# Source look-ups with the one-hot as weight, and a flow split that VectorE starts from PSUM

## The chip, the cores and the metric

The kernel runs on 1 core of one Trainium2 chip. The metric is the device time in microseconds; 0.2% of it, 20 us, is about what a measurement can tell from no change.

## What is computed

Four graph layers over 12500 nodes with 32 features and 400000 edges, sorted by destination. Only the first one (an edge layer with two small networks) is changed. With `h` the normalised node features:

```python
x_past = x[past]
x_future = x[future]
fwd_in = jnp.concatenate([x_future, x_past, edge_attr], axis=1)
flow_fwd = _mlp(fwd_in, W1f, b1f, W2f, b2f)
fwd_agg = jax.ops.segment_sum(flow_fwd, future, num_segments=x.shape[0])
bwd_in = jnp.concatenate([x_past, x_future, edge_attr], axis=1)
flow_bwd = _mlp(bwd_in, W1b, b1b, W2b, b2b)
bwd_agg = jax.ops.segment_sum(flow_bwd, past, num_segments=x.shape[0])
```

`_mlp` is relu(relu(h W1 + b1) W2 + b2). `past` is the source of an edge, `future` its destination. The three later layers are weighted or plain sums over the same edges.

## The kernel before, in words

The edge stage walks over 49 spans of the sorted edges. In a span the edges have been scattered, by the 128-node block of their source, into 98 cells of 128 edges (`records` in HBM, `rec` in SBUF: 32 destination features, 16 edge attributes, weight, source, destination, 51 numbers in all). The 98 cells are worked in 25 units (`UNIT` = 4 cells, the last has 2). One loop iteration holds four spans.

TensorE, per unit u (`period`, all in this order): `first_layer(u)` (L1059, both networks' first layers at once, 512 edges); `gather(u+1)`: four transposes (L1047) put the records into `p_tall`, then twelve bf16 matmuls (L1051; 4 cells, the features split into 3 bf16 parts) look up the source features, with the features `hp` as weight and the one-hot `src_hot` as moving operand, and put them below; in a chunk unit the ranking (L1014, L1007) and near-row matmuls (L1030) of a later span's chunk; `second_layer(u)`: a bias matmul (L1065) and four f32 products with the hidden layer as weight (L1068, two records each), into `p_flow`; `add_up(u-1)`: per cell the counts (L1086), backward sums (L1090) and forward sums (L1091).

A *chunk* is 5 tiles of edges that are being sorted into the cells of the next spans. Units 0, 2, 4, ..., 24 handle one each (at 14 and 24 alike, at 13 only a remainder), so chunk units and plain units alternate, but unit 24 and the next span's unit 0 are both chunk units.

ScalarE, per unit: `activate(u)` (L892, relu of the hidden layer), `copy_tall(u+1)` (L898, `p_tall` to SBUF), chunk copies (L904, L914), `copy_flow(u)` (L923 relu of the flow to bf16 `parts`, L924 the same in f32 to `flow`), `copy_counts(u-1)` (L932, two).

VectorE, per unit: `add_bwd(u-2)` (L818, L819, L822); the flow is split into three bf16 pieces: `left` = flow - first piece (L802), second piece = cast of `left` (L805), third = `left` - second (L808); the one-hots `src_hot` (L768, for u+2), `from_hot` (L777) and the destination comparison (L787, in `parts`); in unit 17 the `indices` of the next span (L752 to L759), for which `turn` (L1036) waits on TensorE; in chunk units `place` (L733 to L741) and `owners` (L717, L725).

Each engine works its own list in order. What crosses engines goes by semaphores: TensorE's `second_layer(u)` waits until `copy_flow(u-1)` has read `p_flow` (`a_flow`), and `add_up(u-1)` until the third piece is written (`v_split`).

Of the kernel before, what the change touches and what calls it, by code (L numbers as in the profile page):

```python
# [7 lines left out]
BF16 = mybir.dt.bfloat16  # L8
# [6 lines left out]
P = 128  # L15
# [26 lines left out]
TALL = 3 * D  # L42
BWD = ALL + 1
TAILED = WINDOW - MAIN + BWD
SIDES = ALL + 2
PLACE = WINDOW + 2 * SIDES
SPLIT = ALL + 1
ROW_BUFFERS = 5
LOOP = 4


def build(nc, a, out, n_nodes, n_edges):
# [12 lines left out]
    CELLS = P * NB  # L65
    ROOM = (P + CHUNK) * NB
# [18 lines left out]
    src_rows = dram("src_rows", [SPANS, NB, P], BF16)  # L85
    meta = dram("meta", [SPANS, P, 2 * NB])
# [13 lines left out]
    with ctx:  # L100
# [160 lines left out]
        with ExitStack() as c:  # L261
            hp = sb("hp", [P, NB, ALL], BF16, c=c)
            bins = sb("bins", [P, NT, 2], BF16, c=c)
            empty = sb("empty", [P, 1, TURN * REC], c=c)
            compare = sb("compare", [P, NC], c=c)
            middle = sb("middle", [P, NC], c=c)
            block_at = sb("block_at", [P, NB], c=c)
            spot = sb("spot", [P, NT], c=c)
            w_stack = sb("w_stack", [TALL, P], c=c)
# [5 lines left out]
            with ExitStack() as t:  # L275
# [10 lines left out]
                block_i = sb("block_i", [P, NB], I32, c=t)  # L286
# [6 lines left out]
                with nc.Block() as block:  # L293
                    @block.sync
                    def _(sp):
# [7 lines left out]
                        sp.wait_ge(s_const, 3)  # L303
                        w1f, w1b = a["L0_gnn_W1f"], a["L0_gnn_W1b"]
                        for n, (d_rows, s_rows, w1) in enumerate(((slice(0, D), slice(D, 2 * D), w1f), (slice(D, 2 * D), slice(0, D), w1b))):
                            cols = slice(n * H, (n + 1) * H)
                            sp.dma_start(w_stack[0:D, cols], w1[d_rows]).then_inc(s_w, DMA)
                            sp.dma_start(w_stack[D:D + DE, cols], w1[2 * D:2 * D + DE]).then_inc(s_w, DMA)
                            sp.dma_start(w_stack[2 * D:3 * D, cols], w1[s_rows]).then_inc(s_w, DMA)
# [13 lines left out]
                    @block.gpsimd  # L323
                    def _(pool):
                        nc.gpsimd.iota(span_i[:, :], pattern=[[1, SPANS]], base=0, channel_multiplier=0).then_inc(made, 1)
                        nc.gpsimd.iota(block_i[:, :], pattern=[[P, NB]], base=0, channel_multiplier=0).then_inc(made, 1)
# [9 lines left out]
                    def _(dve):  # L336
                        nc.vector.memset(xb[:, FULL_BLOCKS, :], 0.0).then_inc(x_zero, 1)
                        nc.vector.memset(w_stack[:, :], 0.0).then_inc(s_const, 1)
# [13 lines left out]
                        if NB > BLOCKS:  # L352
# [12 lines left out]
                        step(nc.vector.tensor_copy(spot[:, 0:HEAD], bins[:, 0:HEAD, 0]))  # L365
                        step(nc.vector.tensor_tensor(spot[:, HEAD:NT].rearrange("p (s t) -> p s t", t=SPAN_TILES),
                                                     bins[:, HEAD:NT, 0].rearrange("p (s t) -> p s t", t=SPAN_TILES),
                                                     span_at[:, 1:SPANS].unsqueeze(2).to_broadcast(by_span), ALU.add))
                        in_chunks = bins[:, :, 0].rearrange("p (n t) -> p n t", t=CHUNK)
                        spots = spot[:, :].rearrange("p (n t) -> p n t", t=CHUNK)  # L370
                        for t in range(1, CHUNK):
                            for e in range(t):
                                twin = same_bin[e % 2][:, :]
                                step(nc.vector.tensor_tensor(twin, in_chunks[:, :, t], in_chunks[:, :, e], ALU.is_equal))
                                step(nc.vector.scalar_tensor_tensor(out=spots[:, :, t], in0=twin, scalar=float(NB), in1=spots[:, :, t], op0=ALU.mult, op1=ALU.add))
# [22 lines left out]
            rec = [sb(f"rec{k}", [P, NB, REC], c=c) for k in range(2)]  # L398
# [10 lines left out]
            src_at = [sb(f"src_at{k}", [P, NB, 2], BF16, c=c) for k in range(2)]  # L409
            info = [sb(f"info{k}", [P, 2 * NB], c=c) for k in range(2)]  # L410
            row_t = sb("row_t", [NB, P], BF16, c=c)
            src_row = [sb(f"src_row{r}", [P, WIDE], BF16, c=c) for r in range(ROW_BUFFERS)]
            src_hot = [sb(f"src_hot{q}", [P, WIDE], BF16, c=c) for q in range(2)]
            tall = [sb(f"tall{q}", [TALL, WIDE], c=c) for q in range(2)]
            hidden = [sb(f"hidden{q}", [P, WIDE], c=c) for q in range(2)]
            flow = [sb(f"flow{q}", [P, UNIT, 2, D], c=c) for q in range(2)]
            left = sb("left", [P, UNIT, 2, D], c=c)
# [16 lines left out]
            backward, forward = slice(WINDOW, WINDOW + ALL), slice(WINDOW + SIDES, WINDOW + SIDES + ALL)  # L434
            tailed = slice(MAIN, WINDOW + BWD)

            (s_tall, s_hidden, s_flow, s_summed, s_counted, s_behind, s_level, s_near, s_turned, s_node) = (
                sem(f"pe_{n}", c) for n in ("tall", "hidden", "flow", "summed", "counted", "behind", "level", "near", "turned", "node"))
            (a_tall, a_hidden, a_flow, a_counted, a_taken, a_held, a_near, a_turned, a_wide, a_node) = (
                sem(f"act_{n}", c) for n in ("tall", "hidden", "flow", "counted", "taken", "held", "near", "turned", "wide", "node"))  # L440
# [12 lines left out]
            LAPS = LOOP * SPAN  # L453

# [99 lines left out]
            with nc.Block() as block:  # L554
                @block.sync
                def _(sp):
                    def fill(z):
                        sp.dma_start(cells_of(z).rearrange("(p n r) c -> p n (r c)", p=P, r=TURN),
                                     empty[:, :, :].to_broadcast([P, NB // TURN, TURN * REC])).then_inc(d_fill[z.k], DMA)
# [23 lines left out]
                    def load_rec(z):  # L583
                        sp.dma_start(rec[z.k][:, :, :], cells_of(z).rearrange("(p b) c -> p b c", p=P)).then_inc(d_rec[z.k], DMA)
# [124 lines left out]
                def _(dve):  # L709
# [17 lines left out]
                    def place(z, m):  # L727
# [10 lines left out]
                        nc.vector.tensor_scalar(slot[:, :], rank[:, :], float(P - 1), float(NB), ALU.min, ALU.mult).then_inc(v_rank, 1)  # L738
# [8 lines left out]
                    def indices(z):  # L747

                        reach(dve, d_rec[z.k], z.h * DMA + DMA)
                        ints = rec[z.k].ap().bitcast(I32)  # L750
                        pairs = [P, NB, 2]
                        nc.vector.tensor_tensor(src_at[z.k][:, :, :], ints[:, :, AT_SRC].unsqueeze(2).to_broadcast(pairs),  # L752
                                                block_at[:, :].unsqueeze(2).to_broadcast(pairs), ALU.subtract).then_inc(v_at, 1)
# [1369 lines left out]
```

## Time and profile before

| | before |
|---|---|
| median of 3 runs | 10134.78 us (10134.54 to 10141.66) |
| profiled execution, time / span | 10141.44 / 10139.5 us |
| TensorE matmuls busy | 8899.7 us (88%) |
| VectorE busy | 6825.0 us (67%) |
| ScalarE busy | 4308.2 us (42%) |
| GpSimd busy | 3191.3 us (31%) |

Some 200 us of set-up are followed by the edge stage, which ends near 6170 us. The three later layers fill the rest. The page's sums mix these stages, so the stretch from 1000 to 5500 us, about 37 spans of nothing but the edge stage, is the one to read. PE is TensorE's matmuls and PEld its weight loads, DVE is VectorE, ACT ScalarE, POOL GpSimd. In a row of the order of time, the first number is the start in us, the second how long the instruction (or the run of alike ones, x4) took; brackets give the idle time before it and what ended it. Matmuls overlap one another, so a group's length is more than the distance to the next group.

### The profile page before, as it was taken

How to read it: one execution, taken by the hardware profiler on the slowest of the kernel's cores; microseconds unless marked ns; L12 is line 12 of the kernel's file. 1: busy time of each engine (PE TensorE's matmuls, PEld its weight loads, DVE VectorE, ACT ScalarE, POOL GpSimd, SP SyncE). 2: the span in 40 equal slices, each digit the busy share in tenths (PEclk: the TensorE clock that was granted, in tenths of full speed). 3: DMA queues.
4: the chain of work that ended last, by engine and by line, in shares of the span. 5: the costliest groups of instructions: out<-in, count | busy, mean ns of one | idle time of the engine just before them, and what ended most of it. 6: DMA issues, size and time to landing. Idle time of an engine off the chain costs nothing. (4 is left out here: it accounts for less than half of the span.)

```text
span 10139.5 us, 289984 instructions
## 1 busy us (share of the span) xinstructions
PE 8899.7 (88%) x92591; PEld 7364.1 (73%) x92591; DVE 6825.0 (67%) x17282; ACT 4308.2 (42%) x9686; POOL 3191.3 (31%) x3133
## 2 busy tenths in 40 slices
PE   1999999999999999999999995577777599698797
PEld 1777777777777777777777773466666599697697
DVE  6888888888888888888888873699999400200100
ACT  1666666666666666666666662122222100000000
POOL 1555555555555555555555540000000000000000
PEclk9999999999999999999999996699999899898799
DMA  5665666555556656555656651233333488685586
GB/s 153 166 165 162 164 165 170 159 163 162 163 162 164 171 161 164 162 165 166 168 160 165 165 132 46 79 113 112 114 110 115 143 294 280 213 294 192 169 294 236
DMA packets 1179051, 1698.66 MB, mean 168 GB/s; under 512 B 397455, under 2 KB 869247, under 8 KB 1168896
## 3 DMA queue, kind: packets, MB, share of 16 engines
q1 hardware_dynamic: 940410, 1469.86, 49.5%
q10 hardware_dynamic: 137410, 132.55, 4.2%
q0 software_dynamic: 100000, 81.80, 2.7%
q8 instruction: 532, 8.72, 0.4%
q14 instruction: 699, 5.73, 0.2%
HBM read 1269.53 MB, written 414.13 MB: 166 GB/s over the span
## 5 line engine op out<-in xcount | busy, mean ns | idle before, releaser
L692 POOL DMA_INDIRECT records<-raw,to_row x3125 | 3190.3, 1021 | 2789.1 <-DVE to_row L741 1924.7
L1091 PE MATMUL p_fwd<-parts 128*96 128x272 bf16 x4802 | 1335.9, 279 | 0.0
L1068 PE MATMUL p_flow<-w,hidden 128*128 128x64 f32 x9604 | 1335.3, 282 | 0.4 <-ACT hidden L892 0.4
L932 ACT ACTIVATE counted<-p_count 128x512 fp8e4<-128x512 f32 x2401 | 1324.0, 614 | 10.5 <-issue 6.7
L1086 PE MATMUL p_count<-parts,from_hot 128*128 128x256 bf16 x4802 | 1312.0, 273 | 7.6 <-DVE parts L808 7.6
L1059 PE MATMUL p_hidden<-tall,w_stack 96*128 96x512 f32 (+1 forms) x2450 | 1257.0, 594 | 38.1 <-issue 37.4
L1068 PEld LDWEIGHTS p_flow<-w,hidden 128*128 128x128 f32 x9604 | 1167.0, 191 | 145.4 <-issue 1.3
L818 DVE TENSOR_TENSOR total<-p_bwd,total 128x388 f32<-128x388 f32 x1225 | 672.9, 549 | 799.9 <-PE p_fwd L1091 722.2
L1047 PEld LDWEIGHTS p_tall<-identity,rec 128*51 128x51 f32 x4802 | 571.6, 126 | 666.1 <-issue 660.1
L1090 PE MATMUL p_bwd<-parts,from_hot 128*128 128x113 bf16 x4802 | 1030.8, 215 | 0.0
L1051 PE MATMUL p_tall<-src_hot,hp 128*32 128x128 bf16 x14406 | 1025.5, 221 | 4.7 <-DVE src_hot L768 4.7
L898 ACT ACTIVATE tall<-p_tall 96x512 f32<-96x512 f32 x1225 | 716.2, 585 | 643.8 <-PE p_tall L1051 634.6
L1051 PEld LDWEIGHTS p_tall<-src_hot,hp 128*32 128x32 bf16 x14406 | 810.5, 97 | 232.1 <-issue 226.4
L892 ACT ACTIVATE hidden<-p_hidden,b 128x512 f32<-128x512 f32 x1225 | 832.5, 680 | 299.9 <-PE p_hidden L1059 244.5
L787 DVE TENSOR_TENSOR parts<-offset_b,info 128x1088 bf16<-128x1088 bf16 x1225 | 865.7, 707 | 0.0
L1829 PE MATMUL l_p_got<-l_hp,l_src_hot 128*128 128x32 bf16 x14406 | 418.8, 177 | 460.1 <-DVE l_src_hot L1717 459.8
L1829 PEld LDWEIGHTS l_p_got<-l_hp,l_src_hot 128*128 128x128 bf16 x14406 | 386.2, 96 | 545.5 <-DVE l_src_hot L1717 370.5
L1047 PE MATMUL p_tall<-identity,rec 128*51 128x128 f32 x4802 | 736.1, 275 | 0.5 <-ACT row_t L938 0.5
L1723 DVE TENSOR_TENSOR l_to_hot<-offset_b,l_info 128x3808 bf16<-128x3808 bf16 x343 | 728.2, 2123 | 0.0
L1841 PE MATMUL l_p_sum<-l_to_hot,l_parts 128*96 128x272 bf16 x4802 | 674.0, 296 | 15.5 <-ACT l_wide L1805 12.7
L1996 PE MATMUL l3a_p_wide<-l3a_piece,l3a_parts 128*97 128x272 fp8e4 x4802 | 569.0, 280 | 95.0 <-DVE l3a_parts L192 95.0
L1996 PE MATMUL l_p_wide<-l_piece,l_parts 128*97 128x272 fp8e4 x4802 | 569.3, 280 | 83.7 <-DVE l_parts L192 83.7
(220 smaller groups left out, 14473.8 us busy)
## 6 DMA issues: line engine op xcount, KB each, us to landing
dst_row<-in_dst SPq DMA_DIRECT2D x625, 320.0 KB
l_piece<-counts SPq DMA_DIRECT2D x343, 476.0 KB
l3a_piece<-counts SPq DMA_DIRECT2D x343, 476.0 KB, 4.4
l3b_piece<-counts SPq DMA_DIRECT2D x343, 476.0 KB, 4.4
counts<-counted SPq DMA_DIRECT2D x1176, 136.0 KB
l_src_row<-src_rows SPq DMA_DIRECT2D x343, 448.0 KB, 4.0
src_row<-src_rows SPq DMA_DIRECT2D x1176, 128.0 KB
rec<-records SPq DMA_DIRECT2D x49, 2499.0 KB, 9.7
```

The lines of the kernel that those rows point to most:

```text
L692: nc.gpsimd.indirect_dma_start(out=records[z.k], out_offset=bass.IndirectOffsetOnAxis(ap=to_row[z.k][:, m, t:t + 1], axis=0), in_=raw[r][: ...
L787: nc.vector.tensor_tensor(parts[q][:, 0:cells_in(u), 0:WINDOW].rearrange("p b (n w) -> p b n w", w=2), offset_b[:, :].rearrange("p (n w) - ...
L892: nc.scalar.activation(hidden[q][:, 0:width], p_hidden[:, 0:width], ACT.Relu, bias=b1[:, 0:1]).then_inc(a_hidden, 1)
L932: nc.scalar.activation(counted[r][:, 2 * n:2 * n + 2, 0:MAIN], p_count[n][:, :].rearrange("p (b w) -> p b w", b=2), ACT.Copy, saturate=Tru ...
L1047: nc.tensor.transpose(p_tall[0:REC, i * P:(i + 1) * P], rec[z.k][:, u * UNIT + i, :], identity[:, :])
L1051: last = nc.tensor.matmul(p_tall[2 * D:3 * D, i * P:(i + 1) * P], hp[:, u * UNIT + i, n * D:(n + 1) * D], src_hot[q][:, i * P:(i + 1) * P] ...
L1059: nc.tensor.matmul(p_hidden[:, 0:width], w_stack[:, :], tall[q][:, 0:width], start=True, stop=True).then_inc(s_hidden, 1)
L1068: last = nc.tensor.matmul(p_flow[:, i * 2 * D:(i + 1) * 2 * D], hidden[q][:, i * P:(i + 1) * P], w2[:, :], start=False, stop=i == cells_in ...
L1086: counting = nc.tensor.matmul(p_count[i // 2][:, (i % 2) * MAIN:(i % 2 + 1) * MAIN], from_hot[q][:, i, :], parts[q][:, i, 0:MAIN], start=T ...
L1090: nc.tensor.matmul(p_bwd[:, i * TAILED:(i + 1) * TAILED], from_hot[q][:, i, :], parts[q][:, i, tailed], start=True, stop=True)
L1091: last = nc.tensor.matmul(p_fwd[0:ALL, 0:WINDOW], parts[q][:, i, forward], parts[q][:, i, 0:WINDOW], start=u == 0 and i == 0, stop=u == UN ...
L1996: last = nc.tensor.matmul(p_wide[k][0:SPLIT, 0:WINDOW], parts[:, q * PIECE + b, :], piece[q][:, b, :], start=q == 0 and b == 0, stop=q == ...
```

## The change

Four things change together.

- The look-ups are turned round: `src_hot` is the weight (128 columns) and `hp` the moving operand (32 columns). The result has edges on the partitions. It goes to `p_tall[:, 0:128]`, from there ScalarE copies it (`copy_src`, new) into `rec`, in front of the cell's record, and the transposes then take source features and record in one go (80 rows instead of 51). `look_up(u+2)` stands behind `second_layer(u)`; before, the look-ups for u+1 stood in `gather(u+1)`.
- VectorE's first split step is max(flow, 0) - first piece straight from `p_flow`. ScalarE's second relu and the tile `flow` are gone, and ScalarE casts the second piece (`mid`, new). `p_flow` is free for the next unit once VectorE has read it (`v_left` instead of `a_flow`).
- VectorE's order in a unit: the first split step comes first, the last one behind `from_hots`.
- For this, records lie so that the same places of four cells are a stride apart (`rec` is 4 x (32 + 25 x 51)), 100 cells instead of 98 are filled and read, set-up computes the new places, and `parts` has both flow sides at an equal distance (736 columns instead of 468).

```diff
@@ set-up, VectorE: where a record goes
-                        step(nc.vector.tensor_copy(spot[:, 0:HEAD], bins[:, 0:HEAD, 0]))
-                        step(nc.vector.tensor_tensor(spot[:, HEAD:NT].rearrange("p (s t) -> p s t", t=SPAN_TILES),
...
+                        step(nc.vector.tensor_scalar(spot[:, :], src_i[:, :], float(UNITS), None, ALU.mult))
+                        step(nc.vector.tensor_single_scalar(src_i[:, :], src_i[:, :], UNIT.bit_length() - 1, ALU.arith_shift_right))
+                        step(nc.vector.tensor_copy(away[:, :], src_i[:, :]))
+                        step(nc.vector.scalar_tensor_tensor(out=spot[:, :], in0=away[:, :], scalar=float(1 - SLOTS), in1=spot[:, :], op0=ALU.mult, op1=ALU.add))
@@ load_rec
-                        sp.dma_start(rec[z.k][:, :, :], cells_of(z).rearrange("(p b) c -> p b c", p=P)).then_inc(d_rec[z.k], DMA)
+                        sp.dma_start(rec[z.k][:, :, D:D + UNITS * REC], cells_of(z).rearrange("(p i u) c -> p i (u c)", p=P, i=UNIT)).then_inc(d_rec[z.k], DMA)
@@ VectorE, split
-                            nc.vector.tensor_tensor(left[:, cells, :, :], flow[q][:, cells, :, :], piece(q, u, 0), ALU.subtract).then_inc(v_left, 1)
-                        elif n == 1:
-                            reach(dve, v_left, j * 2 + 1)
-                            nc.vector.tensor_copy(piece(q, u, 1), left[:, cells, :, :]).then_inc(v_left, 1)
+                            flows = p_flow[:, 0:cells_in(u) * 2 * D].rearrange("p (b f) -> p b f", f=D)
+                            nc.vector.scalar_tensor_tensor(out=left[:, cells, :], in0=flows, scalar=0.0, in1=piece(q, u, 0),
+                                                           op0=ALU.max, op1=ALU.subtract).then_inc(v_left, 1)
                         else:
-                            reach(dve, v_left, j * 2 + 2)
+                            reach(dve, a_mid, j + 1)
@@ ScalarE
+                    def copy_src(z, u):
+                        here = cells_in(u)
+                        reach(act, v_at, z.s * 3 + 3)
+                        reach(act, s_looked, z.s * UNITS + (u + 1))
+                        nc.scalar.activation(rec[z.k][:, 0:here, u * REC:u * REC + D], p_tall[:, 0:here * D].rearrange("p (b f) -> p b f", f=D),
+                                             ACT.Copy).then_inc(a_src, 1)
...
-                        nc.scalar.activation(flow[q][:, 0:here, :, :], flows, ACT.Relu).then_inc(a_flow, 1)
+                        nc.scalar.activation(sides(q, u)[:, :, 0:D], flows, ACT.Relu).then_inc(a_flow, 1)
+
+                    def mid(z, u):
+                        q = (z.k + u) % 2
+                        j = z.s * UNITS + u
+                        here = cells_in(u)
+                        reach(act, v_left, j + 1)
+                        nc.scalar.activation(sides(q, u)[:, :, D:2 * D], left[:, 0:2 * here, :], ACT.Copy).then_inc(a_mid, 1)
@@ TensorE
+                    def look_up(z, u):
...
+                        reach(pe, v_hot, j + 1)
+                        reach(pe, a_tall, j)
+                        for i in range(cells_in(u)):
+                            for n in range(PARTS):
+                                last = nc.tensor.matmul(p_tall[:, i * D:(i + 1) * D], src_hot[q][:, i * P:(i + 1) * P],
+                                                        hp[:, u * UNIT + i, n * D:(n + 1) * D], start=n == 0, stop=n == PARTS - 1)
+                        last.then_inc(s_looked, 1)
...
-                        reach(pe, a_tall, j)
+                        reach(pe, a_src, j + 1)
...
-                        reach(pe, a_flow, j)
+                        reach(pe, v_left, j)
```

TensorE in a chunk unit in the middle of a span, before, from one first layer to the first counts of `add_up`:

```order
L1059 MATMUL p_hidden<-tall,w_stack 128x512
L1047 MATMUL p_tall<-identity,rec 51x128 x4
L1051 MATMUL p_tall<-src_hot,hp 32x128 x12
L1014 MATMUL p_rank<-own,level 128x98 x5
L1007 MATMUL p_rank<-own,behind 128x98 x5
L1030 MATMUL p_flow<-near,near_hot 128x32 x5
L1065 MATMUL p_flow<-b,ones 128x256
L1068 MATMUL p_flow<-w,hidden 128x64 x4
L1086 MATMUL p_count<-parts,from_hot 128x256
```

The same place now:

```order
L1090 MATMUL p_hidden<-tall,w_stack 128x512
L1083 MATMUL p_tall<-identity,rec 80x128 x4
L1039 MATMUL p_rank<-own,level 128x98 x5
L1032 MATMUL p_rank<-own,behind 128x98 x5
L1055 MATMUL p_flow<-near,near_hot 128x32 x5
L1096 MATMUL p_flow<-b,ones 128x256
L1099 MATMUL p_flow<-w,hidden 128x64 x4
L1071 MATMUL p_tall<-hp,src_hot 128x32 x12
L1117 MATMUL p_count<-parts,from_hot 128x256
```

The look-ups moved from behind the transposes to behind the second layer, and their shape turned from 32x128 to 128x32.

VectorE in the same unit, before, from the backward sums (`total`) to the start of the chunk's work (`ranked`):

```order
L818 TENSOR_TENSOR total<-p_bwd,total 128x388
L819 TENSOR_TENSOR most<-p_bwd,most 128x4
L822 CAST counted<-p_bwd 128x4x16
L802 TENSOR_TENSOR left<-flow,parts 128x256
L768 TENSOR_SCALAR src_hot<-src_row,row_id 128x512
L805 CAST parts<-left 128x4x2x32
L808 TENSOR_TENSOR parts<-left,parts 128x4x2x32
L777 TENSOR_TENSOR from_hot<-column_b,src_at 128x512
L787 TENSOR_TENSOR parts<-offset_b,info 128x4x272
L733 TENSOR_TENSOR ranked<-taken,own 128x490
```

And now:

```order
L810 SCALAR_TENSOR_TENSOR left<-p_flow,parts 128x256
L824 TENSOR_TENSOR total<-p_bwd,total 128x388
L825 TENSOR_TENSOR most<-p_bwd,most 128x4
L828 CAST counted<-p_bwd 128x4x16
L775 TENSOR_SCALAR src_hot<-src_row,row_id 128x512
L784 TENSOR_TENSOR from_hot<-column_b,src_at 128x512
L814 TENSOR_TENSOR parts<-left,parts 128x8x32
L794 TENSOR_TENSOR parts<-offset_b,info 128x4x272
L738 TENSOR_TENSOR ranked<-taken,own 128x490
```

The cast is gone, `left` is first, and the third piece stands behind `from_hot`, directly ahead of the long comparison.

ScalarE in the same unit, now, with what each waits for:

```order
L895 ACTIVATE hidden<-p_hidden,b 128x512 [waits pe_hidden]
L901 ACTIVATE tall<-p_tall 80x512 [waits pe_tall]
L940 ACTIVATE parts<-left 128x8x32 [waits dve_left]
L914 ACTIVATE taken<-p_rank 128x98 [waits pe_behind,dve_rank]
L924 ACTIVATE raw<-p_flow 128x5x32 [waits d_raw0,pe_flow]
L933 ACTIVATE parts<-p_flow 128x8x32 [waits dve_split]
L907 ACTIVATE rec<-p_tall 128x4x32 [waits pe_looked,dve_at]
L948 ACTIVATE counted<-p_count 128x2x256 [waits pe_counted] x2
```

New are the middle piece (L940), directly behind the tall copy, and the copy of the looked-up rows (L907), behind the flow; gone is the second relu.

## Rows read from the trace of the kernel before

**Rows 1.** Stretches 1000-5500: us, busy PE/PEld/DVE/ACT/POOL, clock, DMA share, GB/s
```profile
1000.00:5500.00 4500.00, 4408.76 (x42867) 3409.68 (x42866) 3756.30 (x11375) 2867.22 (x6611) 2452.52 (x2401) 0.99 0.60 164
```

**Rows 2.** Order of time, TensorE: start, us, what; [idle before]
```profile
3013.69 1.02 PE L1059 MATMUL p_hidden<-tall,w_stack 96*128 96x512 f32 x2
...
3014.55 0.60 PE L1047 MATMUL p_tall<-identity,rec 128*51 128x128 f32 x4
...
3015.08 0.84 PE L1051 MATMUL p_tall<-src_hot,hp 128*32 128x128 bf16 x12
...
3015.85 0.28 PE L1065 MATMUL p_flow<-b,ones 3*128 3x256 bf16 x1
...
3016.06 1.10 PE L1068 MATMUL p_flow<-w,hidden 128*128 128x64 f32 x8
...
3017.00 0.27 PE L1086 MATMUL p_count<-parts,from_hot 128*128 128x256 bf16 x1
...
3018.11 1.02 PE L1059 MATMUL p_hidden<-tall,w_stack 96*128 96x512 f32 x2
...
3020.95 0.28 PE L1065 MATMUL p_flow<-b,ones 3*128 3x256 bf16 x1
```

**Rows 3.** Order of time, VectorE, the same two units
```profile
3014.20 0.55 DVE L818 TENSOR_TENSOR total<-p_bwd,total 128x388 f32<-128x388 f32 x1
...
3014.87 0.41 DVE L802 TENSOR_TENSOR left<-flow,parts 128x256 f32<-128x256 f32 x1
...
3015.20 0.34 DVE L768 TENSOR_SCALAR src_hot<-src_row,row_id 128x512 bf16<-128x512 bf16 x1
3015.46 0.28 DVE L805 CAST parts<-left 128x256 bf16<-128x256 f32 x1
...
3016.46 0.72 DVE L787 TENSOR_TENSOR parts<-offset_b,info 128x1088 bf16<-128x1088 bf16 x1
...
3018.40 0.56 DVE L818 TENSOR_TENSOR total<-p_bwd,total 128x388 f32<-128x388 f32 x1 [1.23 <-PE p_fwd L1091]
...
3019.93 0.43 DVE L808 TENSOR_TENSOR parts<-left,parts 128x256 bf16<-128x256 f32 x1
...
3020.28 0.42 DVE L777 TENSOR_TENSOR from_hot<-column_b,src_at 128x512 bf16<-128x512 bf16 x1
...
3020.61 0.72 DVE L787 TENSOR_TENSOR parts<-offset_b,info 128x1088 bf16<-128x1088 bf16 x1
...
3021.24 0.41 DVE L733 TENSOR_TENSOR ranked<-taken,own 128x490 bf16<-128x490 bf16 x1
...
3023.64 0.55 DVE L818 TENSOR_TENSOR total<-p_bwd,total 128x388 f32<-128x388 f32 x1
```

**Rows 4.** Order of time, ScalarE: same units, and the next layer
```profile
3017.20 0.39 ACT L923 ACTIVATE parts<-p_flow 128x256 bf16<-128x256 f32 x1 [0.65 <-PE p_flow L1068]
...
3017.75 1.09 ACT L932 ACTIVATE counted<-p_count 128x512 fp8e4<-128x512 f32 x2
...
3019.17 0.69 ACT L892 ACTIVATE hidden<-p_hidden,b 128x512 f32<-128x512 f32 x1 [0.33 <-PE p_hidden L1059]
...
7202.98 0.58 ACT L1795 ACTIVATE l_parts<-l_msg 128x448 bf16<-128x448 f32 x1 [0.55 <-DVE l_msg L1734]
```

**Rows 5.** Order of time, next layer's look-ups on TensorE
```profile
7202.47 1.11 PEld L1829 LDWEIGHTS l_p_got<-l_hp,l_src_hot 128*128 128x128 bf16 x42 [1.21 <-DVE l_src_hot L1717]
7202.48 1.22 PE L1829 MATMUL l_p_got<-l_hp,l_src_hot 128*128 128x32 bf16 x42 [0.94 <-DVE l_src_hot L1717]
```

**Rows 6.** Waits, 1000 to 5500: us in total, times, longest
```profile
PE p_flow L1036 <- DVE src_at L752: 58.4, 37, 1.6
```

**Rows 7.** Order of time, VectorE, set-up
```profile
104.97 1.79 DVE L362 TENSOR_SCALAR src_i<-src_i 128x3125 int32<-128x3125 int32 x1
...
113.70 3.41 DVE L366 TENSOR_TENSOR spot<-bins,span_at 128x3120 f32<-128x3120 bf16 x1
```

**Rows 8.** Order of time, TensorE, first layer at a loop's end
```profile
3275.33 2.07 PE L1059 MATMUL p_hidden<-tall,w_stack 96*128 96x512 f32 x2 [4.36 <-issue]
```

More of the change, by code:

```diff
@@ L64, in build @@
     EVACS = -(-NB // 2)
-    CELLS = P * NB
-    ROOM = (P + CHUNK) * NB
+    SLOTS = UNITS * UNIT
+    CELLS = P * SLOTS
+    ROOM = (P + CHUNK) * SLOTS
     ROWS = -(-(n_nodes + WINDOW) // P) * P
@@ L433, in build @@
             at_near = UNIT * 2 * D
-            backward, forward = slice(WINDOW, WINDOW + ALL), slice(WINDOW + SIDES, WINDOW + SIDES + ALL)
+            forward = slice(PLACE - ALL, PLACE)
             tailed = slice(MAIN, WINDOW + BWD)
[L437 to L440, printed above, removed]
+            (s_tall, s_hidden, s_flow, s_summed, s_counted, s_behind, s_level, s_near, s_turned, s_node, s_looked) = (
+                sem(f"pe_{n}", c) for n in ("tall", "hidden", "flow", "summed", "counted", "behind", "level", "near", "turned", "node", "looked"))
+            (a_tall, a_hidden, a_flow, a_counted, a_taken, a_held, a_near, a_turned, a_wide, a_node, a_src, a_mid) = (
+                sem(f"act_{n}", c) for n in ("tall", "hidden", "flow", "counted", "taken", "held", "near", "turned", "wide", "node", "src", "mid"))
             (v_init, v_hot, v_from, v_to, v_split, v_left, v_total, v_own, v_near, v_to_row, v_rank, v_full, v_at, v_new) = (
@@ L835, in period @@
                         for u in range(UNITS):
+                            if u >= 1 or not z.first:
+                                split(*ago(z, u - 1), 0)
                             if u >= 2 or not z.first:
@@ L839, in period @@
                                 add_old(z.before())
-                            if u >= 1 or not z.first:
-                                split(*ago(z, u - 1), 0)
                             if u + 2 < UNITS:
@@ L879, in _ @@
                     final = Span(LAST)
+                    split(final, UNITS - 1, 0)
                     add_bwd(final, UNITS - 2)
-                    for n in range(3):
-                        split(final, UNITS - 1, n)
+                    split(final, UNITS - 1, 1)
                     add_bwd(final, UNITS - 1)
@@ L963, in period @@
                                 copy_tall(after, 0)
+                            if u >= 1 or not z.first:
+                                mid(*ago(z, u - 1))
                             for which, m in z.chunks_at(u):
@@ L977, in period @@
                             copy_flow(z, u)
+                            if u + 2 < UNITS:
+                                copy_src(z, u + 2)
+                            elif not z.last:
+                                copy_src(after, u + 2 - UNITS)
                             if u >= 1 or not z.first:
```

136 lines of the change are left out of this document (70 added, 66 removed).

## The prediction, made before the result was known

> **What bounds the kernel now.** I read the stretches first. Between 1000 and 5500 us, deep in the edge stage, TensorE is busy 4408.8 of 4500 us at a granted clock of 0.99, VectorE 3756.3, ScalarE 2867.2 [rows 1]. So TensorE sets the pace and VectorE is second with 83%. The order of time shows how. A unit without a chunk ("plain") goes from one first layer to the next in 4.42 us (3013.69 to 3018.11), one with a chunk ("chunk unit") in 5.09: up to the bias matmul it takes 2.84 us (18.11 to 20.95) where the plain one takes 2.16, and the rest is alike [rows 2]. Units alternate, save that a span begins and ends with a chunk unit and has a half unit last, so a pair costs 9.51 us. VectorE needs 2.40 us for a chunk alone (21.24 to 23.64) and runs into the plain unit, where it recovers and then waits (1.23 us) [rows 3]. That lag costs nothing now, because nothing that TensorE needs early comes from VectorE. This is what the reader should keep in mind.
>
> Below, t is the time from the start of a unit's first layer.
>
> **The look-ups on TensorE.** Twelve matmuls with 32 weight columns and 128 moving columns take 0.77 us with the gap behind them (15.08 to 15.85) [rows 2]. They become twelve with 128 weight columns and 32 moving ones. The layer after this stage already does exactly that: 42 such loads lie in 1.11 us and 42 matmuls in 1.22 us, about 26 ns apart [rows 5]. 12 x 0.026 = 0.31, and with the same gap of 0.1 us 0.40 us: 0.37 less per unit. The transposes have 80 weight columns instead of 51, but are paced by their 128 moving columns (four in 0.53) [rows 2]: nothing. A row of f32 loads bounds the look-up from above: eight of them with 128 columns need 0.94 us [rows 2], 0.12 each.
>
> The Trainium skill, "TensorE: Matmul & The Clock Gate", section "LDWEIGHTS", gives a load as its columns over 1.2 GHz, which is 107 ns for 128 columns and speaks against the swap. Its section "Back-to-back issue gap" has a floor of about 25 ns per small matmul. By the first rule the twelve would take 1.3 us, by the second 0.30. Rows 5 side with the second.
>
> If TensorE alone counted, a chunk unit would take 5.09 - 0.37 = 4.72. The plain unit can't follow fully. Its look-ups stood between the transposes and the second layer and covered ScalarE's hidden activation: that starts at t = 1.06 (18.11 to 19.17) and lasts 0.69 [rows 2, 4]. The look-ups now stand behind the second layer, so this can't start before 1.06 + 0.69 + 0.05 = 1.80, and the unit takes 1.80 + 0.94 + 0.40 + 1.11 (17.00 to 18.11) = 4.25 instead of 4.05.
>
> **The split, and who waits for it.** VectorE loses a cast (0.28), and its difference now reads PSUM. That operation isn't in the trace: the lower bound is the same difference from SBUF, 0.41 (pitch 0.33, 14.87 to 15.20), the upper the 388-wide add from PSUM, 0.55 (pitch at most 0.48) [rows 3]. I take 0.42 and pitch 0.33, as 256 elements are nearer to the first. ScalarE loses the second relu and gains a 256-wide copy (the middle) and a 128-wide one (looked-up rows). The middle lies between 0.38 (256 wide from PSUM, as the 0.39 here) and 0.58 (448 wide from SBUF) [rows 4]; I take 0.40. ScalarE's sum stays near 3.4 us per unit, under the pace.
>
> Three waits are new. TensorE's bias matmul waits for VectorE's difference of the unit before, which is queued behind all of that unit's chunk work; behind it on TensorE stand the second layer, the look-ups and the sums. VectorE's last difference waits for ScalarE's middle, with the 272-wide comparison and the chunk work queued behind. ScalarE's middle stands behind the tall copy. Worked through a chunk unit:
> hidden 1.06; tall copy 0.56 later, at 1.62 (two evictions take 1.09 together, so they start some 0.5 apart, and the hidden one is the longest at 0.69) [rows 4]; middle 0.47 later, 2.09 to 2.49; VectorE's last difference at 2.54, although it could start at 0.29 + 0.67 + 0.26 + 0.33 = 1.55: it idles 1.0 us. Comparison 0.35 later, 2.89; chunk work 0.63 later, 3.52; done 2.40 later, 5.92 [rows 3]. The difference for the plain unit then runs from 5.92 to 6.34, so the bias matmul, 4.72 + 1.40 = 6.12 by TensorE, goes at 6.39 and the second layer at 6.60 instead of 4.72 + 1.80 = 6.52. VectorE goes on: add-up 6.25, source rows 0.67 later 6.92, one-hot 7.18, last difference 7.51 to 7.94 (0.43) [rows 3]. TensorE's sums, ready at 6.60 + 0.94 + 0.40 = 7.94, wait to 7.99 and end the pair at 9.10.
> So the pair gives 9.51 - 9.10 = 0.41, not the 0.74 of the matmuls, and its chain runs through ScalarE and VectorE.
>
> **The span of 25 units.** Nine pairs x -0.41 = -3.7. The pair with the index work: the turn matmul waited 1.6 us for VectorE's indices [rows 6], which stand behind the comparison; that moves from t = 2.77 (16.46) [rows 3] to 7.51 + 0.35 - 4.72 = 3.14, and the look-ups, hidden in that wait before, now follow it: +0.36 + 0.40 in the plain unit, -0.37 in the chunk unit, +0.4. The pair before the half unit was short by half a gather (0.55), and the chain of 9.10 knows no half: 8.96 to 9.10, +0.1. Units 24, 0 and 1: two chunk units in a row leave VectorE late at unit 1's bias (t = 2.2 instead of 1.4), so 3 x -0.37 + 0.8 leaves about -0.2 (an estimate). Sum -3.4 per span, x 49 = -165.
> Set-up: three more passes at 1.79 and one at 3.41 over the 3125 tiles, all on VectorE's serial chain [rows 7], with slightly larger fills about +10. Total -155. The profiled execution's own time is 10141.4 (span 10139.5), 6.7 above the median of the runs, which is less than a thousandth: it should become 9986, and the median 10134.8 - 155 = 9980.
>
> **Rivals.**
> (A) The middle comes in time, and TensorE is the bound nearly everywhere: a pair takes 4.72 + 4.25 = 8.97, unit 1 isn't late and the index wait doesn't grow. For it: ScalarE's steps need only be 0.1 us quicker in each pair. Against: the order on ScalarE is fixed, and the tall copy can't start before 1.5. 2.4 us more per span x 49: about 9860. Chance 0.18.
> (B) The clock. The turn wait grows from 1.6 to 2.8 us. With waits of 1.6 the clock is 0.99 [rows 1]; after one of 4.4 us at the loop's end the first layer takes 2.07 instead of 1.02 [rows 8], the lower of the two levels. That unit cost some 2.2 us more; 48 times, +105: 10085. For it: 2.8 lies between the two waits. Against: nearer to the one that harmed nothing. 0.10.
> (C) The other side: the chain through the middle is longer than the pair was. The difference from PSUM at its upper bound adds 0.15 and the middle at 0.58 adds 0.18 to every pair, since neither has cover on the chain. The pair then gains 0.08, the index pair and the one before the half unit lose 0.7 and 0.5, the span gains nothing: 49 x 0.6 + 10 on top, about 10170. It decides from +0.28 us per pair. Against: both row neighbours are wider than the new operations. 0.12.
> (D) The look-ups load at full price, at the f32 row's 0.12 per load: 1.4 us, a pair 1.3 us longer, 12 x 1.3 x 49 = +760, some 10900. Rows 5 are this very shape. 0.02. The skill's "LDWEIGHTS" rule above is what it rests on.
> That the swap isn't done as said is excluded by the order of instructions.
>
> **The numbers.** Forecast 0.53, own range 9930 to 10040. A 0.18, B 0.10, C 0.12, D 0.02, and 0.05 for a chain between forecast and C that leaves no difference. A measurement here tells 0.2% (20 us) from no change. Faster: 0.53 + 0.18 + 0.10 = 0.81. Same 0.05. Slower 0.12 + 0.02 = 0.14. The range takes in A and B and leaves out C, D and the rest (0.19): 9850 to 10110.
>
> **What would show it.** Twelve look-ups within 0.4 us behind the second layer. Chunk units near 4.7 and plain ones near 4.4. VectorE idle about 1 us in a chunk unit before its last difference, put down to ScalarE's middle; the plain unit's bias matmul put down to VectorE's difference. The turn wait near 2.8 us, and the clock still near 0.99. I am wrong if the plain units are at 4.25 or less (A), if the first layer often takes 2 us (B), if the new difference takes over 0.5 or the middle over 0.5 (C), or if the landing of the records, now in 512 rows of 5.1 KB instead of 128 of 20 KB, holds VectorE up.

## The result, and the profile after

The changed kernel takes 10204.39 us (median of 4 runs, 10199.03 to 10209.3) against 10134.66 us (10134.33 to 10141.66): the ratio is 1.0069, with an interval of 1.0055 to 1.0082. It is slower by 70 us, where 155 less was forecast. The profiled execution took 10209.3, its span 10207.4.

The stretch of [rows 1] in the kernel after, with the same columns:

```profile
1000.00:5500.00 4500.00, 4076.84 (x42310) 3171.43 (x42308) 3487.71 (x10304) 3044.08 (x7433) 2454.62 (x2367) 0.96 0.60 163
```

TensorE was busy 4409 us here and is now busy 4077. Its clock is 0.96 instead of 0.99. So TensorE has less to do and waits more. It waits for this (waits of that stretch: us in total, times, longest; before, the only one for another engine of this size was [rows 6]):

```profile
PE p_flow L1096 <- DVE left L810: 209.9, 363, 1.2
PE p_flow L1061 <- DVE src_at L758: 108.4, 36, 3.2
PE p_flow L1129 <- DVE left L810: 30.4, 28, 1.3
...
PE p_count L1117 <- DVE parts L814: 12.2, 43, 0.4
```

One pair of units (a chunk unit, then a plain unit) in order of time, TensorE (before: [rows 2]):

```profile
3003.15 1.02 PE L1090 MATMUL p_hidden<-tall,w_stack 80*128 80x512 f32 x2
...
3005.12 0.28 PE L1096 MATMUL p_flow<-b,ones 3*128 3x256 bf16 x1
3005.32 1.10 PE L1099 MATMUL p_flow<-w,hidden 128*128 128x64 f32 x8
3006.26 0.45 PE L1071 MATMUL p_tall<-hp,src_hot 128*128 128x32 bf16 x12
3006.57 0.27 PE L1117 MATMUL p_count<-parts,from_hot 128*128 128x256 bf16 x1
...
3007.67 1.02 PE L1090 MATMUL p_hidden<-tall,w_stack 80*128 80x512 f32 x2
...
3009.66 0.26 PE L1096 MATMUL p_flow<-b,ones 3*128 3x256 bf16 x1 [0.53 <-DVE left L810]
3009.86 1.10 PE L1099 MATMUL p_flow<-w,hidden 128*128 128x64 f32 x8
3010.80 0.46 PE L1071 MATMUL p_tall<-hp,src_hot 128*128 128x32 bf16 x12
3011.34 0.28 PE L1117 MATMUL p_count<-parts,from_hot 128*128 128x256 bf16 x1
...
3012.45 1.02 PE L1090 MATMUL p_hidden<-tall,w_stack 80*128 80x512 f32 x2
```

The same pair on VectorE (before: [rows 3]), and ScalarE's middle piece:

```profile
3005.72 0.42 DVE L814 TENSOR_TENSOR parts<-left,parts 128x256 bf16<-128x256 f32 x1 [0.92 <-ACT parts L940]
...
3009.10 0.42 DVE L810 SCALAR_TENSOR_TENSOR left<-p_flow,parts 128x256 f32<-128x256 f32 x1
...
3010.70 0.41 DVE L814 TENSOR_TENSOR parts<-left,parts 128x256 bf16<-128x256 f32 x1
...
3004.80 0.58 ACT L901 ACTIVATE tall<-p_tall 80x512 f32<-80x512 f32 x1
3005.28 0.41 ACT L940 ACTIVATE parts<-left 128x256 bf16<-128x256 f32 x1
```

The chain of the prediction is there (t counts from the first layer at 3003.15): the tall copy at t = 1.65, the middle at 2.13 to 2.54, VectorE idle for 0.92, its last difference at 2.57. The next unit's difference runs from 5.95 to 6.37, the bias matmul after it, the last difference of the plain unit from 7.55 to 7.96. The look-ups take 0.31 us to the counts where nothing holds them (6.26 to 6.57). A pair takes 9.30 us, 0.21 less than before; 0.41 was forecast.

The turn unit, TensorE, and then the clock around it (windows: us, busy PE/PEld/DVE/ACT/POOL, clock, DMA share, GB/s):

```profile
3035.57 1.03 PE L1090 MATMUL p_hidden<-tall,w_stack 80*128 80x512 f32 x2
...
3039.99 0.26 PE L1061 MATMUL p_flow<-identity_b,src_at 128*100 128x128 bf16 x1 [2.95 <-DVE src_at L758]
...
3040.39 1.85 PE L1099 MATMUL p_flow<-w,hidden 128*128 128x64 f32 x8
...
3044.24 1.02 PE L1090 MATMUL p_hidden<-tall,w_stack 80*128 80x512 f32 x2
```

```profile
3040.00:3042.00 2.00, 2.00 (x10) 1.81 (x11) 0.51 (x2) 0.00 (x0) 1.70 (x2) 0.64 0.72 157
3042.00:3044.00 2.00, 2.00 (x24) 1.58 (x24) 0.42 (x1) 1.30 (x4) 0.99 (x2) 0.51 0.97 164
3044.00:3046.00 2.00, 2.00 (x21) 1.42 (x20) 1.35 (x5) 1.31 (x4) 0.00 (x0) 1.00 0.34 94
```

After a wait of 2.95 us the work behind it runs at the lower level (0.5 of 2.4 GHz) for over 3 us. The unit takes 8.67 us. The same happens around the half unit, for which the forecast had only an estimate. The lines are unit 23's bias matmul, unit 24's first layer, unit 1's node matmuls (`node`, which gather the sums of the span before, ahead of unit 1's bias), and windows of the clock behind unit 23:

```profile
3069.34 0.26 PE L1096 MATMUL p_flow<-b,ones 3*128 3x256 bf16 x1 [0.90 <-DVE left L810]
...
3072.93 1.06 PE L1090 MATMUL p_hidden<-tall,w_stack 80*128 80x256 f32 x2
...
3084.22 0.65 PE L1129 MATMUL p_flow<-gather_parts,wide 96*68 96x32 f32 x8 [1.08 <-DVE left L810]
```

```profile
3070.00:3072.00 2.00, 1.91 (x25) 1.62 (x25) 1.76 (x5) 0.71 (x3) 1.59 (x2) 0.82 0.33 101
3072.00:3074.00 2.00, 2.00 (x11) 1.45 (x10) 0.74 (x4) 1.06 (x2) 1.50 (x2) 0.50 0.29 43
3074.00:3076.00 2.00, 2.00 (x25) 1.79 (x24) 0.69 (x4) 1.51 (x4) 1.01 (x1) 0.83 0.88 172
```

How often it happens, counted over the stretch from 1000 to 5500 us: behind the turn wait (2.95 to 3.2 us) the clock fell in all 36 spans, behind unit 23's wait (0.90 in most) in 17 of 36, behind unit 1's (1.08 in most) in 15 of 28. The kernel before had it too, behind 8 of its 37 turn waits, though all of them are 1.6 us long. One of the eight:

```profile
2875.17 0.26 PE L1036 MATMUL p_flow<-identity_b,src_at 128*98 128x128 bf16 x1 [1.58 <-DVE src_at L752]
```

```profile
2877.00:2879.00 2.00, 2.00 (x11) 1.26 (x10) 0.59 (x3) 1.77 (x5) 0.96 (x1) 0.53 0.61 153
```

One span by its units (each from one hidden activation to the next, us; 25 units from 3036.63 after, 25 units from 3024.26 before), and beside it the mean difference over the 47 spans between the first and the last:

| units | before | after | difference | mean difference | forecast |
|---|---|---|---|---|---|
| 2-12, 13-16, 19-22 | 90.84 | 88.59 | -2.25 | -2.61 | -3.7 |
| 17, 18 (turn, and the chunk unit behind) | 11.35 | 13.18 | +1.83 | +1.92 | +0.4 |
| 23, 24, 0, 1 | 17.60 | 20.16 | +2.56 | +2.10 | -0.1 |
| sum | 119.79 | 121.93 | +2.14 | +1.41 | -3.4 |

The span shown is one of those in which the clock fell behind unit 23, and one of its plain units is slower than the others, so it loses more than the mean. Over the whole stage the last forward sum moved by 70.5 us, the first layer of all by 8.4 (set-up; +10 was forecast), which leaves 62.1 / 49 = 1.3 per span. The later layers are as they were.

### The profile page after: what moved, and what is told of

It reads as the page before. It is cut to its first block and busy times, and to the rows that moved or that the text cites. A ratio compares the mean times of both kernels' runs of the same rounds, so it can differ in the third digit from the quotient of the medians.

```text
span 10207.4 us, 289160 instructions
## 1 busy us (share of the span) xinstructions
PE 8522.9 (83%) x92591; PEld 7095.7 (70%) x92591; DVE 6540.2 (64%) x16058; ACT 4599.9 (45%) x10911; POOL 3268.0 (32%) x3133
## 5 line engine op out<-in xcount | busy, mean ns | idle before, releaser
L697 POOL DMA_INDIRECT records<-raw,to_row x3125 | 3267.1, 1045 | 2791.4 <-DVE to_row L746 1948.0
L948 ACT ACTIVATE counted<-p_count 128x512 fp8e4<-128x512 f32 x2401 | 1383.6, 597 | 321.8 <-PE p_count L1117 284.1
L1117 PE MATMUL p_count<-parts,from_hot 128*128 128x256 bf16 x4802 | 1358.7, 283 | 54.1 <-DVE parts L814 16.4
L1090 PE MATMUL p_hidden<-tall,w_stack 80*128 80x512 f32 (+1 forms) x2450 | 1289.5, 609 | 32.8 <-issue 32.8
L1083 PEld LDWEIGHTS p_tall<-identity,rec 128*80 128x80 f32 x4802 | 565.1, 121 | 691.5 <-issue 683.7
L814 DVE TENSOR_TENSOR parts<-left,parts 128x256 bf16<-128x256 f32 x1225 | 508.1, 415 | 582.8 <-ACT parts L940 544.8
L1083 PE MATMUL p_tall<-identity,rec 128*80 128x128 f32 x4802 | 748.3, 278 | 1.3 <-ACT rec L907 0.8
L901 ACT ACTIVATE tall<-p_tall 80x512 f32<-80x512 f32 x1225 | 702.6, 574 | 12.0 <-PE p_tall L1083 11.5
L1122 PEld LDWEIGHTS p_fwd<-parts 128*96 128x96 bf16 x4802 | 617.4, 129 | 73.2
L933 ACT ACTIVATE parts<-p_flow 128x256 bf16<-128x256 f32 x1225 | 460.2, 376 | 401.0 <-PE p_flow L1099 400.2
```

Of the source, the lines that this page charges most:

```text
L697: nc.gpsimd.indirect_dma_start(out=records[z.k], out_offset=bass.IndirectOffsetOnAxis(ap=to_row[z.k][:, m, t:t + 1], axis=0), in_=raw[r][: ...
L948: nc.scalar.activation(counted[r][:, 2 * n:2 * n + 2, 0:MAIN], p_count[n][:, :].rearrange("p (b w) -> p b w", b=2), ACT.Copy, saturate=Tru ...
L1083: last = nc.tensor.transpose(p_tall[0:FEED, i * P:(i + 1) * P], rec[z.k][:, i, u * REC:u * REC + FEED], identity[:, :])
L1090: nc.tensor.matmul(p_hidden[:, 0:width], w_stack[:, :], tall[q][:, 0:width], start=True, stop=True).then_inc(s_hidden, 1)
L1117: counting = nc.tensor.matmul(p_count[i // 2][:, (i % 2) * MAIN:(i % 2 + 1) * MAIN], from_hot[q][:, i, :], parts[q][:, i, 0:MAIN], start=T ...
L1122: last = nc.tensor.matmul(p_fwd[0:ALL, 0:WINDOW], parts[q][:, i, forward], parts[q][:, i, 0:WINDOW], start=u == 0 and i == 0, stop=u == UN ...
```

## The experiments

All ratios below are against the kernel before, run on the same chip. Its medians there were 10133 to 10139, so differences between runs in us are good to some 5 us.

**The middle piece ahead of the hidden activation** in even units (except unit 0).

```diff
                         for u in range(UNITS):
+                            if u % 2 == 0 and u > 0:
+                                mid(z, u - 1)
                             activate(z, u)
...
-                            if u >= 1 or not z.first:
+                            if u % 2 == 1 or (u == 0 and not z.first):
                                 mid(*ago(z, u - 1))
```

> The changed kernel, with one thing moved on ScalarE: in chunk units (even, save unit 0) the middle piece is cast ahead of the hidden activation instead of behind the tall copy. Theory 1 (the chain ScalarE middle, VectorE last piece, comparison, chunk work, next difference, TensorE's bias matmul sets the pair of units): VectorE no longer idles 0.9 us in the chunk unit, the bias matmul of the plain unit isn't late, a pair falls from 9.30 to about 8.8, and the time from 10204 to 9860 to 9950. Theory 2 (the loss is the turn wait and the halved clock alone, the chain is harmless): at most the turn wait shortens, 10150 to 10200.

Measured: 9921.01 us, ratio 0.9783 (0.9767 to 0.98). This is 283 us less than the changed kernel. The waits of TensorE that are left, and VectorE's before its last difference (388 us in the changed kernel):

```profile
PE p_flow L1063 <- DVE src_at L758: 98.4, 39, 3.2
PE p_flow L1131 <- DVE left L810: 29.3, 29, 1.0
PE p_flow L1101 <- ACT hidden L895: 11.9, 38, 0.3
...
DVE parts L814 <- ACT parts L940: 135.2, 364, 2.3
```

The bias waits are gone altogether, and the pair is 4.51 + 4.33 = 8.84. So the place of the middle on ScalarE, and not a price on VectorE, sets the pair in the changed kernel. Two of the costly places stay: the turn unit (6.7 to 9.8, median 8.2) and unit 1. There, after a wait of 1.00 us, the clock goes to the lower level again, and the unit takes 7.17. It does so behind all 29 such waits of the stretch:

```profile
3052.03 0.65 PE L1131 MATMUL p_flow<-gather_parts,wide 96*68 96x32 f32 x8 [1.00 <-DVE left L810]
...
3056.17 1.59 PE L1092 MATMUL p_hidden<-tall,w_stack 80*128 80x512 f32 x2
```

**The turn two units later** (with its copy and the rows behind it; VectorE's index work stays where it was).

```diff
+                @property
+                def turn_at(self):
+                    return self.index_at if self.first else self.index_at + 2
...
-                            if not z.last and u == z.index_at:
+                            if not z.last and u == z.turn_at:
                                 turn(after)
```

> The changed kernel, with the turn matmul, its copy and the store of the rows two units later (unit 19 instead of 17), VectorE's index work staying in unit 17, so that TensorE doesn't wait for it. Theory 2 (turn wait of 3.0 us and the clock it costs): unit 17 falls from 8.7 to about 5, 48 x 3.6 = 175 us less, near 10030, the clock over the stage near 0.98. Theory 1 alone (the wait only covers VectorE's recovery): the units behind it grow, and less than 60 us are gained.

Measured: 10010.97 us, ratio 0.9871 (0.9855 to 0.9888), 193 less than the changed kernel. Unit 17 takes 4.8 us in most spans and unit 19 takes 4.9, the clock of the stretch is 0.98. The bias waits stay (221.2 us in 374 places). The loss has two parts, of which this is one.

**The same in the kernel before.**

> The kernel before with the turn matmul two units later and nothing else: the fair partner of that move. It takes away the 1.6 us wait: 48 x 1.6 = 77 us, near 10060. If the wait only let VectorE recover, nothing.

Measured: 10049.43 us, ratio 0.991 (0.9894 to 0.9927). The kernel before had this loss too: 85 us, of which its 48 waits of 1.6 us are 77. The change raised it to 193.

**Filling the turn wait:** 22 matmuls that nobody reads, into `p_flow`, between unit 17's transposes and its turn. Work is added, the wait remains.

```diff
                             if not z.last and u == z.index_at:
+                                if not z.first:
+                                    for _ in range(22):
+                                        nc.tensor.matmul(p_flow[:, 0:256], ones[:, :], offset_b[:, 0:256], start=True, stop=True)
                                 turn(after)
```

> The changed kernel, with 22 matmuls of 256 columns of constants (overwritten, unused) put into TensorE's wait ahead of the turn matmul, 0.107 us each, so the wait stays and TensorE is busy in it. Theory (the wait lowers the clock, and the matmuls behind it run at the lower level): unit 17 falls from 8.7 to about 7.2, 48 x 1.45 = 70 us less, near 10135, and no halved clock behind the turn. Rival (the clock's share is nothing, the wait itself is all): 10204 or a little more.

Measured: 10122.83 us, ratio 0.9983 (0.9973 to 0.9992), 82 less than the changed kernel. The turn unit takes 7.17 and stays at full clock (order of time of TensorE, then the window):

```profile
3000.51 2.56 PE L1155 MATMUL p_flow<-offset_b,ones 128*128 128x256 bf16 x22 [0.54 <-DVE left L810]
...
3003.32 1.10 PE L1099 MATMUL p_flow<-w,hidden 128*128 128x64 f32 x8
```

```profile
3002.00:3004.00 2.00, 2.00 (x18) 1.60 (x17) 1.44 (x4) 0.00 (x0) 1.42 (x2) 1.00 0.93 284
```

Averaged over the spans, unit 17 takes 9.04 us in the changed kernel and 7.26 here: 1.78 x 48 = 85, as much as the whole gain of 82. The turn matmul goes no earlier, at t = 4.43 here and 4.42 in the changed kernel, and the clock falls behind none of the 37 turns in the stretch. So this is the share of the clock at the turn; by subtraction the other 111 of the 193 are left for the wait itself. One thing was not expected: unit 23 waits 0.90 us as before, but now the clock falls behind it in 3 of 37 spans instead of 17 of 36.

**The look-ups alone:** look-ups and records of the change, the split of before (two relus on ScalarE, three steps on VectorE, `p_flow` free with `a_flow`).

```diff
+                            nc.vector.tensor_tensor(left[:, cells, :], flow[q][:, cells, :], piece(q, u, 0), ALU.subtract).then_inc(v_left, 1)
+                        elif n == 1:
+                            reach(dve, v_left, j * 2 + 1)
+                            nc.vector.tensor_copy(piece(q, u, 1), left[:, cells, :]).then_inc(v_left, 1)
...
+                        nc.scalar.activation(flow[q][:, 0:2 * here, :], flows, ACT.Relu).then_inc(a_flow, 1)
...
-                        reach(pe, v_left, j)
+                        reach(pe, a_flow, j)
```

> One part alone: the look-ups with the one-hot as weight, with the new record layout; the flow split is as in the kernel before (two relus on ScalarE, cast on VectorE, TensorE waits for ScalarE only, VectorE's old order). Theory 1 (the look-up turn-round is good, the split is what cost): chunk units 4.5, plain units bound by the hidden activation at 4.2, pair 8.75; with the turn wait at some 2.6 us 9830 to 9920. Rival (the look-ups' new place or the turn wait is the loss): 10130 or more.

Measured: 10079.13 us, ratio 0.9944 (0.9928 to 0.9961). Less than the changed kernel by 125, but neither the theory's 9830 to 9920 nor the rival's 10130 or more. A pair takes 4.51 + 4.62 = 9.13; the turn unit is the worst of all with 10.3 us in many spans (9.8 on average):

```profile
PE p_flow L1063 <- DVE src_at L759: 115.1, 37, 3.1
PE p_count L1119 <- DVE parts L816: 112.0, 337, 0.5
```

VectorE's backlog from the chunk reaches the third piece late even without a wait for ScalarE, and the turn takes what is left.

**The look-ups alone, with the late turn.**

> Look-ups and records of the change with the split of before, and the turn two units later. The same step took 194 us off the changed kernel and 85 us off the kernel before, and the look-ups alone have the longest turn wait of all (3.1 us, turn unit 10.28 us). Theory: the late turn takes 200 to 260 us off 10079, so 9820 to 9880. The new split, with the middle early, is then worth 130 to 190 us to the kernel with both edits (9689), because without it TensorE's counts still wait 0.3 us for the third piece in every pair. Rival: the look-ups carry all of the gain and the split nothing once the turn is out of the way: 9700 or less.

Measured: 9853.95 us, ratio 0.9723 (0.9707 to 0.974), as the theory had it.

**The split alone,** put into the kernel before, whose look-ups stay in `gather`.

> The other part alone: the kernel before with the new split (difference from PSUM on VectorE, middle on ScalarE behind the tall copy, VectorE's new order, TensorE waiting for VectorE's difference), look-ups and records as before. Theory 1 (the middle, behind a tall copy that the look-ups make later still, holds VectorE): middle done at t = 3.1 in each unit, VectorE idle 1.6 us in the chunk unit, TensorE's sums of the plain unit 0.4 us late, a pair 9.9 instead of 9.5: 10300 to 10400. Rival (one pass less on VectorE is a gain or nothing): 10050 to 10140.

Measured: 10540.77 us, ratio 1.0398 (1.0381 to 1.0416), 140 us above the worse end of what was expected. A pair takes 5.09 + 4.97 = 10.06, 0.55 more than before, and the turn unit 8.69. ScalarE and VectorE in one of its chunk units, whose first layer starts at 3004.22:

```profile
3006.49 0.59 ACT L896 ACTIVATE tall<-p_tall 96x512 f32<-96x512 f32 x1 [0.52 <-PE p_tall L1058]
3006.99 0.40 ACT L928 ACTIVATE parts<-left 128x256 bf16<-128x256 f32 x1
...
3007.43 0.43 DVE L808 TENSOR_TENSOR parts<-left,parts 128x256 bf16<-128x256 f32 x1 [1.55 <-ACT parts L928]
```

With the old look-ups the tall copy can't start before 2.27, and all that stands behind it is 0.6 us later than in the changed kernel (1.65).

**The middle early and the turn late.**

> The changed kernel with both moves: the middle cast ahead of the hidden activation in chunk units, and the turn matmul two units later. If the two losses are separate, the turn unit falls from 8.2 (as it is with the early middle) to 4.5, 48 x 3.7 = 178 us under the 9921 of the early middle alone: 9740 to 9790. If the late turn only moves the wait to the units behind, 9860 or more.

Measured: 9688.58 us, ratio 0.9554 (0.9538 to 0.957), 51 better than the better end of what was expected. The two edits together give 516 us where they give 283 and 193 one by one. Much of the extra 40 lies in units 23 to 1 (0.6 us per span): behind unit 1's wait, still 1.0 us long, the clock falls 10 times in the stretch instead of 29 with the early middle alone. Why, no run shows.

**The difference at the end of the unit, in the changed kernel:** VectorE takes it right behind the unit's main work, ahead of `owners`, instead of first in the next unit.

```diff
-                            if u >= 1 or not z.first:
-                                split(*ago(z, u - 1), 0)
...
+                            split(z, u, 0)
                             for which, m in z.owners_at(u):
```

> The changed kernel with one move: the difference from PSUM of unit u at the end of unit u on VectorE, not at the start of unit u+1. Theory, that a pair's chain runs through the middle and VectorE's backlog and that the bias matmul's wait for the difference is only one of its ends: the bias waits (210 us in 363 places between 1000 and 5500 us) go, the counts wait for the third piece instead, and no more than half of the 210 x 1.1 us over the edge stage comes back: 10060 to 10150, with the turn wait still near 3 us. Rival, that the bias wait itself is the cost of the split: 9950 to 10000, as the middle ahead of the hidden layer gave.

Measured: 10103.59 us, ratio 0.9965 (0.9951 to 0.9979), 101 less than the changed kernel. The bias waits are gone, and others have come:

```profile
DVE parts L814 <- ACT parts L938: 385.6, 411, 2.0
...
PE p_count L1115 <- DVE parts L814: 135.5, 365, 0.4
```

VectorE's 386 us for the middle are unchanged (388), and TensorE meets the backlog at the third piece instead, as the theory had it. In the 19 ordinary units the wait at which the loss shows is not its cause: they give 0.53 us per span. Units 23, 24, 0 and 1 give 1.39, nearly three quarters of the gain. Behind the waits of units 23 and 1, now 0.44 us or less, the clock falls once in the stretch, at unit 23, and no longer at unit 1.

**The same on top of middle early and turn late.**

> The kernel with both moves, and VectorE's difference of a unit moved ahead of its one-hots for the next chunk (owners), so that TensorE's node and bias matmuls get p_flow 0.8 us sooner behind a chunk unit. Theory (unit 1, behind two chunk units in a row, waits 1.0 us there and its matmuls then run at the lower clock, 5.7 to 7.2 us instead of 4.7): 1 to 2 us less per span, 50 to 100 us under the kernel with both moves. Rival (nothing waits for the difference once the middle is early): no change within 20 us.

Measured: 9641.4 us, ratio 0.9512 (0.9497 to 0.9528). That is 47 us under middle early and turn late, just short of the 50 to 100 expected, and the shortest time of all. In its stretch TensorE is nearly always busy, at 0.99; what is left of waits is small but for the loop's ends (stretch, then TensorE's waits in it):

```profile
1000.00:5500.00 4500.00, 4382.50 (x47080) 3430.09 (x47081) 3898.68 (x11477) 3371.63 (x8275) 2718.51 (x2638) 0.99 0.67 181
```

```profile
PE p_hidden L1094 <- issue: 29.6, 9, 4.5
PE p_flow L1103 <- ACT hidden L897: 14.3, 41, 0.3
PE p_count L1121 <- DVE parts L818: 9.0, 32, 0.3
```

**Taken together** (medians, us):

| look-ups | split | turn as it was | turn two units later |
|---|---|---|---|
| before | before | 10134.66 | 10049.43 |
| new | before | 10079.13 | 9853.95 |
| new | new, middle behind the tall copy (the change) | 10204.39 | 10010.97 |
| new | new, middle ahead of the hidden layer in even units | 9921.01 | 9688.58 |

Down the right column, without the long wait for the turn: the look-ups give 195 us, the split as it was built takes 157 back, and the same split with one instruction of ScalarE moved gives 165 instead. The change failed by the place of the middle piece and by the turn wait with the clock that it costs, not by the cost of any operation that it added. VectorE's new order of steps was never tried without the new split, so its own share is not known.

## Why the prediction was wrong

The sign was wrong: forecast 9980 (9850 to 10110), measured 10204.

- **The look-ups** were right and a little too careful: 0.31 instead of 0.40 us per unit, and the way to the bias matmul fell by 0.87 (2.84 to 1.97) instead of 0.77, so a chunk unit takes 4.52, not 4.72. The rule of the Trainium skill ("TensorE: Matmul & The Clock Gate", "LDWEIGHTS"), which spoke against the swap with 107 ns per load, is not borne out here: twelve loads and their matmuls lie in 0.45 us.
- **The split's own costs** were right: the difference from PSUM takes 0.41 us (0.42 assumed), the middle 0.40 (0.40), VectorE idles 0.92 (1.0). Rival C's mechanism, a longer chain through dearer operations, did not occur. Rival A was not reached in the changed kernel; moving the middle gave it (pair 8.84, forecast 8.97).
- **"A pair gives 0.41"** is the first step that failed: 0.21. On VectorE the chain was right within 0.03 us. What was mis-sized is the hand-over to TensorE, 0.05 in the sum: the bias matmul came 0.14 behind the end of the difference (6.37 to 6.51), and the counts 0.23 behind the end of the third piece (7.96 to 8.19). The latter sets the pair's end: 7.96 + 0.23 + 1.11 = 9.30. The 0.20 saved more in the chunk unit were worth nothing, as the chain doesn't run through TensorE there. By the mean column of the table that is (3.7 - 2.61) x 49 = 53 us.
- **"The turn pair +0.4"** is the second. The wait was nearly right (2.95, forecast 2.8), its consequence wrong: rival B (clock) is what happened, with a chance of 0.10. The two rows it was weighed by stood at 1.6 and 4.4 us, and the choice between them went by nearness to a wait taken for harmless by the stretch's mean clock of 0.99. It was not: behind 8 of 37 of those waits the clock had fallen. At full clock the turn unit takes 7.17 (the run with filler; forecast 7.02), with the lower one 8.67 or more. The filler run prices it: 82 us. B had said 105. In the sum the term is (1.92 - 0.4) x 49 = 74 us.
- **"Units 24, 0 and 1 about -0.2" and "before the half unit +0.1"** are the third and the largest: +2.56 instead of -0.1 in the span shown. On the mean of the spans it is +2.10, and (2.10 + 0.1) x 49 = 108 us. These were estimated, not worked through. Worked through, unit 23 has only two transposes to do, so TensorE reaches its bias earlier and waits 0.90 instead of 0.53; the two chunk units in a row make unit 1's node matmuls wait 1.08 (the forecast of 0.8 was near); and the part not seen at all is the clock, at the lower level for over 3 us behind unit 23's wait (windows above), in 15 spans of the stretch behind unit 1's. Unit 1 takes 5.7 us without that and 7.2 with it. Unit 1 took 7.12 and 5.62 us in two spans of the version with early middle and late turn, and 5.12 in one where the difference is taken earlier too; the waits are gone there (31 x 1.0 us in the stretch before), and the kernel is 47 us faster (9688.58 to 9641.4).

So the chain of the forecast (through the middle and VectorE's backlog) was there, and early middle confirms it, but the mechanism was not complete: the fall of the clock behind single waits was left to a rival. Three terms were set too favourably, two of them by this one cause. The forecast took each wait at its length, while some of them also cost the clock behind them.

What stays open: why a wait of 0.90 us at unit 23 is followed by the lower clock and the 0.53 us of the ordinary pairs is not, and why the same 0.90 us is in one span and isn't in another (17 of 36, with filler at the turn 3 of 37; unit 1's 1.0 us with the early middle 29 of 29, with the late turn beside it 10 of 31). No run changed that wait's length alone, and its length can't be all that counts.

## What to carry to other kernels

When one engine's step is handed to another, the new step's place in that engine's list matters more than its price: here one 0.41 us instruction behind a 0.58 us copy cost more than all look-ups saved, and moving it turned 157 us lost into 165 won. Follow the chain through every irregular unit (double work, half work, index work), not only through the regular pair; here six of 25 units lost 4.0 us per span on average and the other 19 gained 2.6. Price a new wait of TensorE with what its clock does behind it. Look for that behind the single waits that the kernel already has: the mean clock of a long stretch, 0.99 here, hid eight falls.

## What the runs showed of the hardware

- The granted clock fell to the lower of its levels (0.5 of 2.4 GHz) behind single waits in a stage in which TensorE was otherwise busy nearly all the time: behind all 36 of some 2.95 us or more, all 29 of 1.0 us with the early middle, 17 of 36 at unit 23 (0.90 us in most), and 8 of 37 of 1.6 us in the kernel before. In the spans shown it stayed there for over 3 us. Behind the 0.53 us waits of the ordinary pairs it did not fall. Matmuls without use in the wait kept the clock up and gave 82 us, though they added work.
- From the end of VectorE's difference to the bias matmul passed 0.14 us; from the end of the third piece to the counts, before which the kernel has several more waits in a row, 0.23 us. Whether those make the difference no run shows. 0.05 had been assumed for both.
- A 128-column bf16 weight load with 32 moving columns takes 26 ns per pair of instructions in a row (0.31 us for 12), and 256 elements from PSUM through maximum and difference take VectorE no longer than the plain difference from SBUF (both 0.41 us).
